# A two-layer vision tower on one core: the attention stage's instruction order rewritten in rounds, and fewer rank instructions in its second stage

## The chip, the cores and the metric

The kernel runs on one core of a Trainium2 chip. The metric is the device time of one execution in microseconds (us); lower is better. A core has five engines that run their own instruction lists and meet at semaphores: TensorE (PE, matmuls and transposes; its weight loads are shown apart as PEld), VectorE (DVE), ScalarE (ACT), GpSimd (POOL) and SyncE (SP, which here only issues DMAs).

## The reference, cut to what matters

64 images are cut into patches; an image gives 196 tokens of 64 values. Then come, each added to its input:

```
h = patches @ W + b                                   # 196 tokens x 64
q = LN(h) @ Wq (8 heads); k, v shared by all heads    # v is re-read as (196, 64) from its (64, 196) memory order
h += Wo @ reshape(softmax(q k^T / sqrt(8)) v)         # the context is re-read as (512, 196)
h += mixture(LN(h))       # 8 experts; a token keeps its 2 best gates, ties to the lower index; softmax over these
y = LN(h); z = linear attention (8 heads; softmax of q over 4 ranks, of k over the tokens) + y
h += z + MLP(LN(z))
y = LN(h); h += y + FFN(y) * w   only for the 97 tokens of an image with the largest router weight w
```

## The kernel before, in words

The images go in 32 pairs, in two stages one after the other. **Stage 1** (`body1` of each engine) makes the tokens and the attention; **stage 2** (`body2`) does the experts, the linear attention, the MLP and the routed FFN. Nothing of stage 2 starts on TensorE before the last pair has left stage 1 (`pe.wait_ge(S["wo_added"], NP)`).

In each stage every engine runs a loop over iterations `i` (`run_lagged`), and the body is a list written out by hand: `at(lag, step, ...)` emits `step` for pair `j = i - lag`. The list of an engine is the order of its queue; what crosses engines is semaphore waits at the head of the steps. Each engine counts its lags by itself, so only differences of lag on one engine mean anything.

Steps of stage 1 for a pair, in the order of the data. An image pair has four units `u` (image, half of the rows); a unit has eight heads.

- `load_x` (SP), `spread_x` (POOL, four copies), `tok_part` (PE, 16 matmuls in four calls), `store_tok` (ACT).
- `h0_turn` (PE), `attn_stats` (DVE), `rstd_pow` (POOL), `attn_apply` (DVE), `turn_a` (PE), `store_xt` (ACT), `v_mm` (PE), `store_v` (DVE), and `write_v`, `read_v` through DRAM (SP).
- `g_mm` 0 and 1 (PE) and `store_g` 0 to 3 (ACT): the query side for all heads.
- `scores` 0 to 7 (PE, two a unit), `neg_max` (DVE, 16), `exps` (ACT, 16 steps of two activations that also sum), into banks 2 to 5 that `slot_banks` hands out in turn by the list `SLOTS`.
- `turn_probs` (PE, 16 steps of four transposes, alternately to banks 1 and 6), `store_probs` (bank 1 by DVE, bank 6 by ACT).
- `weigh_v`, `store_pv` (DVE), `turn_ctx` (PE), `normalise` (DVE, with the sums inverted by `invert_sums`), once a unit and all in bank 7; `write_ctx`, `read_ctx` through DRAM (SP).
- `out_proj` 0 to 3 (PE), `add_attention` (DVE), `h1_turn` (PE), `store_h1` (ACT).

On TensorE these steps use the array in four shapes. `g_mm` and `scores` contract over 64 rows and the upper and lower half of the array work side by side (**row tiles**). All transposes use the **whole array**. `tok_part`, `weigh_v` and `out_proj` give 64 output rows a matmul, and the left and right half work side by side (**column tiles**). `v_mm` uses **quarters** (64 by 64).

Steps of stage 2 that the change touches: `gate_scores` and `gate_weights` (DVE) with `gate_ranks` (POOL) between them rank the eight gates of a token; `rank_ties` and `rank_tokens` (DVE) count for each token how many router weights are larger (or equal and earlier); `k_max` (DVE), `k_exp` (ACT), `k_norm` (DVE), `l1_kt` (PE) make the softmax of k over the tokens and turn it; `store_m` (DVE) keeps the small matrix that is built from it.

Line numbers: L605 is every matmul (helper `mm`), L1313 every DVE tensor-tensor (helper `tt`); L767 is `turn_probs`, L1115 `exps`, L1433 every layer norm's apply, L1417 and L1421 its statistics, L1647 `rank_ties`, L1656 `rank_tokens`, L455 the POOL's power.

Of the kernel before, what the change touches and what calls it, by code (L numbers as in the profile page):

```python
# [20 lines left out]
ALU = mybir.AluOpType  # L21
# [19 lines left out]
EPS = 1e-5  # L41

# [53 lines left out]
def vit_tower(nc, a, out):  # L96
    B = a["x"].shape[0]
    NP = B // 2
    with ExitStack() as ctx:
# [101 lines left out]
        tied = sb("tied", [CH, G, EXPERTS, EXPERTS])  # L201
# [23 lines left out]
        kmax, ksum, krec = sb("kmax", [32, 2]), sb("ksum", [32, 2]), sb("krec", [32, 2])  # L225
# [30 lines left out]
        sems("xm_t xm_hi xm_split gate_ready gate_link gate_rank gate_exp comb_ready comb_stored cb_ready cb_stored ff1_ready "  # L256
# [27 lines left out]
        SLOTS = ["q0", "q1", "q2", "q3", "q4", "q5", "g0", "q6", "g1", "q7"]  # L284
# [75 lines left out]
        def _(sp):  # L360
# [68 lines left out]
        def _(pool):  # L429
            k = 0  # L430
            for t, v in ((ident, 0.0), (ident2, 0.0), (tie_tok, 1.0), (tie_exp, 1.0), (half, -0.5), (eps, EPS), (pick, 0.0)):
                nc.gpsimd.memset(t[:], v).then_inc(S["consts_ready"], 1)
                k += 1
# [66 lines left out]
            def body1(i, live):  # L500

                def at(lag, step, *args):
                    if live(lag):
                        step(i - lag, *args)

                at(1, spread_x, 3)
                at(1, rstd_pow, "a")
                at(0, spread_x, 0)
                at(0, spread_x, 1)
                at(0, spread_x, 2)  # L510
# [3 lines left out]

            def gate_ranks(j):

                pool.wait_ge(S["gate_link"], GATE_LINKS * j + 5)
                nc.gpsimd.tensor_tensor(tied[:, :, :, :], tied[:, :, :, :],
                                        tie_exp[:, :, :].unsqueeze(1).to_broadcast([CH, G, EXPERTS, EXPERTS]),
                                        ALU.mult).then_inc(S["gate_rank"], 1)  # L520
                pool.wait_ge(S["gate_rank"], 2 * j + 1)
                nc.gpsimd.tensor_tensor(above[:, :, :, :], above[:, :, :, :], tied[:, :, :, :],
                                        ALU.add).then_inc(S["gate_rank"], 1)
# [41 lines left out]
            def body(i, live):  # L565
# [19 lines left out]
                at(0, gate_ranks)  # L585
# [5 lines left out]
        def _(pe):  # L591
# [226 lines left out]
            def body1(i, live):  # L818
# [10 lines left out]
                at(3, turn_probs, 3, 2)
                at(3, turn_probs, 3, 3)  # L830
                at(2, scores, 1)
                at(2, scores, 2)
                at(3, turn_ctx, 2)
# [4 lines left out]
                at(2, turn_probs, 0, 0)  # L838
                at(2, turn_probs, 0, 1)
                at(1, h0_turn)  # L840
                at(3, weigh_v, 3)
                at(2, scores, 3)
                at(2, turn_probs, 0, 2)
                at(3, turn_ctx, 3)
                at(2, turn_probs, 0, 3)
                at(2, scores, 4)
                at(2, turn_probs, 1, 0)
                at(2, weigh_v, 0)
                at(1, turn_a)
                at(2, scores, 5)  # L850
                at(2, turn_probs, 1, 1)
                at(2, turn_ctx, 0)
                at(2, turn_probs, 1, 2)
                at(1, v_mm)
                at(1, g_mm, 0)
                at(2, turn_probs, 1, 3)
                at(2, turn_probs, 2, 0)
                at(2, scores, 6)
                at(2, turn_probs, 2, 1)
                at(2, weigh_v, 1)  # L860
                at(4, out_proj, 0)
                at(4, out_proj, 1)
                at(2, turn_probs, 2, 2)
                at(2, turn_probs, 2, 3)
                at(1, g_mm, 1)
                at(2, scores, 7)
                at(2, turn_ctx, 1)
                at(2, turn_probs, 3, 0)
                at(1, scores, 0)
# [223 lines left out]
        def _(act):  # L1093
# [58 lines left out]
            def body1(i, live):  # L1152
# [5 lines left out]
                at(2, store_g, 2)  # L1158
                at(2, store_g, 3)
# [4 lines left out]
                at(2, exps, 0, 1)  # L1164
                at(3, store_probs, 3, 3)
                at(5, store_h1)
                at(2, exps, 0, 2)
                at(2, exps, 0, 3)
                at(2, exps, 1, 0)
                at(2, exps, 1, 1)  # L1170
                at(1, store_tok)
                at(2, store_probs, 0, 1)
                at(2, store_probs, 0, 3)
                at(2, exps, 1, 2)
                at(2, exps, 1, 3)
                at(2, exps, 2, 0)
                at(1, store_xt)
                at(2, exps, 2, 1)
                at(2, store_probs, 1, 1)
                at(2, exps, 2, 2)  # L1180
                at(2, exps, 2, 3)
                at(2, store_probs, 1, 3)
                at(1, store_g, 0)
                at(1, store_g, 1)
                at(2, store_probs, 2, 1)
                at(2, exps, 3, 0)
                at(2, exps, 3, 1)
                at(2, store_probs, 2, 3)
# [120 lines left out]
        def _(dve):  # L1309
# [192 lines left out]
            def body1(i, live):  # L1502
# [11 lines left out]
                at(2, neg_max, 1, 0)
                at(2, neg_max, 1, 1)
                at(2, store_probs, 0, 0)
                at(1, attn_stats)
                at(3, store_pv, 3)
                at(2, neg_max, 1, 2)
                at(2, store_probs, 0, 2)  # L1520
                at(3, normalise, 3)
                at(2, neg_max, 1, 3)
                at(1, attn_apply)
                at(2, neg_max, 2, 0)
                at(2, invert_sums, 0)
                at(2, store_probs, 1, 0)
                at(2, neg_max, 2, 1)
                at(2, store_pv, 0)
                at(2, neg_max, 2, 2)
                at(2, neg_max, 2, 3)  # L1530
                at(2, store_probs, 1, 2)
                at(2, normalise, 0)
                at(2, invert_sums, 1)
                at(1, store_v)
                at(2, invert_sums, 2)
                at(2, store_probs, 2, 0)
                at(2, neg_max, 3, 0)
                at(2, neg_max, 3, 1)
                at(2, store_pv, 1)
                at(2, store_probs, 2, 2)  # L1540
                at(2, neg_max, 3, 2)
                at(2, normalise, 1)
                at(2, neg_max, 3, 3)
                at(1, neg_max, 0, 0)
                at(2, store_probs, 3, 0)
                at(4, add_attention)
                at(1, neg_max, 0, 1)
# [13 lines left out]
            def gate_scores(j):  # L1561
# [9 lines left out]
                L.mark(tt(above[:, :, :, :], other, own, ALU.is_gt))  # L1571
                L.mark(tt(tied[:, :, :, :], other, own, ALU.is_equal))

            def gate_weights(j):
# [3 lines left out]
                dve.wait_ge(S["gate_rank"], 2 * j + 2)  # L1578
# [230 lines left out]
```

## Time and profile before

| what | value |
|---|---|
| time, median of 3 runs | 1953.56 us (1950.2 to 1954.52) |
| the profiled execution's own time | 1950.02 us |
| its span, first to last instruction | 1948.3 us |
| busy: PE, DVE, ACT, POOL | 93%, 79%, 69%, 52% |
| granted TensorE clock, mean | 0.967 |

The span is what the trace shows; the time of the same execution is 1.7 us more. Matmuls are pipelined and their ends are modelled, so that one's end lies behind the next one's start; a step's cost on PE is read from start to start.

### The profile page before, as it was taken

The page shows a single profiled execution, that of the slowest core. Times are in us where ns is not written, and L with a number is a line of the kernel's source. Part 1 is how long each engine was busy: PE and PEld are TensorE (multiplying, and loading weights), DVE is VectorE, ACT ScalarE, POOL GpSimd, SP SyncE. Part 2 cuts the span into 40 slices and gives each one's busy share as a digit, 9 for nine tenths or more (in the row PEclk, how much of TensorE's full clock was granted, in tenths as well). Part 3 has the DMA queues.
Part 4 walks back from the last instruction along what each step waited for, and adds up shares of the span by engine and source line. Part 5 has one row for each costly group of instructions (what it writes and reads, how often), then busy time and mean ns, then how long its engine had stood idle before and what let it go on. Part 6 is the DMA issues. An engine that isn't in the chain of part 4 may idle for free.

```text
span 1948.3 us, 43171 instructions
## 1 busy us (share of the span) xinstructions
PE 1815.7 (93%) x14156; PEld 1267.8 (65%) x14156; DVE 1540.3 (79%) x5031; ACT 1336.0 (69%) x3834; POOL 1019.4 (52%) x1042
## 2 busy tenths in 40 slices
PE   3899999999999999999879999999999999999976
PEld 3566666666666666666546676766667677666755
DVE  6477677777767776777648999999999999999984
ACT  0576777676767767766646777777777777777752
POOL 3554454355445544544046666766666676666642
PEclk7799999999999999999989999999999999999985
DMA  7266545554655565453200000000000000000000
GB/s 109 46 115 118 110 97 114 110 107 97 120 111 101 107 115 112 97 115 85 80 2 1 4 5 5 4 6 5 4 6 6 5 4 5 6 4 5 6 5 7
DMA packets 138780, 105.20 MB, mean 54 GB/s; under 512 B 45184, under 2 KB 125888, under 8 KB 138560
## 3 DMA queue, kind: packets, MB, share of 16 engines
q1 hardware_dynamic: 131376, 101.32, 26.8%
q10 hardware_dynamic: 7184, 1.14, 0.6%
q8 instruction: 115, 1.88, 0.4%
q14 instruction: 105, 0.86, 0.2%
HBM read 70.31 MB, written 32.11 MB: 53 GB/s over the span
## 4 chain that ended last, share of the span: by engine, by line
PE 63%; DVE 26%; issue 4%; POOL 4%; ACTq 1%; ACT 1%; DMA 1%; POOLq 0%; DVEq 0%; SPq 0%
PE bank L605 46%; PE bank L767 11%; DVE prob_t L1433 4%; DVE prob_t L1656 4%; DVE x_parts L1313 3%; POOL prob L530 3%; PE bank L789 3%; DVE prob_t L1647 2%; DVE prob L1558 2%; DVE kl L1313 2%; DVE n L1433 1%; DVE ctx_sb L1313 1%; PE bank L719 1%; DVE st L1417 1%; ACTq L1097 1%
## 5 line engine op out<-in xcount | busy, mean ns | idle before, releaser
L1115 ACT ACTIVATE prob<-bank,nmax 98x196 f32<-98x196 f32 x1024 | 423.3, 430 | 76.4 <-DVE nmax L1448 54.3
L497 POOL COPY hid<-x_sb 64x1568 f32<-64x1568 f32 x128 | 390.3, 3050 | 139.4 <-DVE y_a L1433 105.5
L1199 ACT ACTIVATE hid<-bank,b_c 128x392 f32<-128x392 f32 x512 | 278.9, 584 | 98.2 <-PE bank L605 96.9
L1448 DVE TENSOR_REDUCE nmax<-bank 98x2 f32<-98x392 f32 x512 | 277.3, 558 | 85.2 <-PE bank L605 84.6
L767 PE MATMUL bank<-ident,prob 98*98 98x98 f32 x2048 | 246.1, 253 | 0.3 <-ACT prob L1115 0.3
L1126 ACT ACTIVATE prob_t<-bank 98x392 f32<-98x392 f32 x256 | 127.9, 500 | 171.8 <-PE bank L767 171.6
L767 PEld LDWEIGHTS bank<-ident,prob 98*98 98x98 f32 x2048 | 182.8, 127 | 78.5 <-issue 76.4
L605 PE MATMUL bank<-x_a,g_sb 64*98 64x196 f32 x2048 | 224.5, 343 | 2.5 <-ACT prob L1115 1.5
L1115 ACT ACTIVATION_READ_ACCUMULATOR prob<-bank,nmax 98x1 f32 x1024 | 216.6, 211 | 0.0
L1459 DVE COPY prob_t<-bank 98x392 f32<-98x392 f32 x256 | 142.9, 558 | 92.3 <-PE bank L767 88.7
L605 PE MATMUL bank<-x_parts,w_hi 128*128 128x392 f32 x512 | 197.8, 386 | 0.4 <-ACT hid L1199 0.3
L605 PE MATMUL bank<-hid,w_t 128*64 128x392 f32 x1024 | 196.8, 505 | 0.6 <-ACT hid L1199 0.6
L605 PE MATMUL bank<-prob_t,v_tok 98*64 98x392 f32 x1024 | 195.4, 502 | 1.1 <-DVE ctx_sb L1313 0.9
L605 PEld LDWEIGHTS bank<-x_a,g_sb 64*98 64x98 f32 x2048 | 156.1, 162 | 53.5 <-issue 26.9
L453 POOL TENSOR_TENSOR ve_a<-mv_a,eps 98x4 f32<-98x4 f32 x32 | 6.4, 201 | 345.7 <-DVE mv_a L1421 345.7
L605 PE MATMUL bank<-x_parts,w_lo 128*128 128x392 f32 x512 | 174.6, 341 | 0.0
L530 POOL TENSOR_TENSOR prob<-prob 128x392 f32<-128x392 f32 x96 | 107.5, 1120 | 126.6 <-DVE prob L1558 118.9
L455 POOL TENSOR_TENSOR rstd<-ve,half 98x4 f32<-98x4 f32 x128 | 133.1, 1040 | 10.0
L605 PEld LDWEIGHTS bank<-x_parts,w_hi 128*128 128x128 f32 x512 | 96.5, 189 | 50.8 <-issue 45.1
L1482 DVE COPY ctx_t<-bank 128x392 f32<-128x392 f32 x128 | 72.2, 564 | 58.2 <-PE bank L605 58.2
L605 PEld LDWEIGHTS bank<-prob_t,v_tok 98*64 98x64 f32 x1024 | 65.0, 136 | 64.3 <-issue 54.4
L605 PEld LDWEIGHTS bank<-hid,w_t 128*64 128x64 f32 x1024 | 62.1, 136 | 62.5 <-issue 53.0
(241 smaller groups left out, 3919.1 us busy)
## 6 DMA issues: line engine op xcount, KB each, us to landing
x_sb<-in_x_dram SPq DMA_DIRECT2D x192, 196.0 KB, 5.1
ctx_scratch<-ctx_sb SPq DMA_DIRECT2D x128, 196.0 KB
ctx_r<-ctx_scratch SPq DMA_DIRECT2D x64, 392.0 KB, 3.5
v_scratch<-v_lin SPq DMA_DIRECT2D x32, 98.0 KB, 2.2
v_tok<-v_scratch SPq DMA_DIRECT2D x64, 49.0 KB
out_dram<-ctx_sb SPq DMA_DIRECT2D x64, 49.0 KB
hid<-in_L_ffn_W_dram SPq DMA_DIRECT2D x1, 512.0 KB
hid<-in_L_ffn_W_dram ACTq DMA_DIRECT2D x1, 512.0 KB
```

Of the source, the lines that this page charges most:

```text
L455: nc.gpsimd.tensor_tensor(rstd[n][:, :], ve[n][:, :], half[:, :], ALU.pow).then_inc(S[f"pow_{n}"], 1)
L497: nc.gpsimd.tensor_copy(dst, src[:, :, :, HALF_PX * half:HALF_PX * (half + 1)])\
L530: nc.gpsimd.tensor_tensor(prod[:, 0, :], prod[:, 0, :], prod[:, ep, :], ALU.add).then_inc(S["prod_sum"], 1)
L605: return nc.tensor.matmul(o, l, r, start=start, stop=stop)
L767: last = nc.tensor.transpose(bank[PT_BANK[t % 2]][0:CH, q * CH:(q + 1) * CH], p[:, 4 * hh + q, tc * CH:(tc + 1) * CH], ident[0:CH, 0:CH])
L1115: last = nc.scalar.activation(prob[c][0:CH, n * TOK:(n + 1) * TOK], bank[b][0:CH, i * TOK:(i + 1) * TOK], ACT.Exp, bias=nmax[c][:, n:n + 1 ...
L1126: nc.scalar.activation(prob_t[c][0:CH, q * 4 * CH:(q + 1) * 4 * CH], bank[6][0:CH, 0:4 * CH], ACT.Copy).then_inc(S["pt_act"], 1)
L1199: nc.scalar.activation(hid[:, ep % 2, q % 4, :], bank[q % 2][:, 0:PAIR], ACT.Relu, bias=b1_c[:, q:q + 1]).then_inc(S["relu_done"], 1)
L1313: return V.tensor_tensor(o, x, y, op)
L1433: last = V.tensor_scalar(o, x, mv[n][:, g, 0:1], rstd[n][:, g:g + 1], ALU.subtract, ALU.mult)
L1448: V.tensor_reduce(nmax[c][:, n:n + 3:2], bank[slot_banks("q", j, s // 2)[k % 2]][0:CH, 0:PAIR].rearrange("p (n t) -> p n t", n=2), AX_X, A ...
L1459: V.tensor_copy(prob_t[c][0:CH, q * 4 * CH:(q + 1) * 4 * CH], bank[1][0:CH, 0:4 * CH]).then_inc(S["pt_dve"], 1)
```

## The change

Stage 1: the lists of PE, ACT, DVE, POOL and SP are put in another order, with other lags, and `SLOTS` puts `g0` and `g1` after the eight scores. No step of stage 1 changes in itself. Stage 2: the token rank is one instruction a group instead of two (difference against a tie constant of 0 or of the negative smallest normal number, with the count accumulated); the gate ranks use the same constant, two DVE instructions as before and no POOL instruction; the softmax of k is not normalised before it is turned, but its two sums are inverted and applied in `store_m`.

```diff
-        SLOTS = ["q0", "q1", "q2", "q3", "q4", "q5", "g0", "q6", "g1", "q7"]
+        SLOTS = ["q0", "q1", "q2", "q3", "q4", "q5", "q6", "q7", "g0", "g1"]
...
-for t, v in ((ident, 0.0), (ident2, 0.0), (tie_tok, 1.0), (tie_exp, 1.0), (half, -0.5), (eps, EPS), (pick, 0.0)):
+for t, v in ((ident, 0.0), (ident2, 0.0), (tie_tok, TIE), (tie_exp, TIE), (half, -0.5), (eps, EPS), (pick, 0.0)):
...
+    at(5, rstd_pow, "a")
+    at(4, spread_x, 0)
+    at(4, spread_x, 1)
+    at(4, spread_x, 2)
+    at(4, spread_x, 3)
...
+    at(4, turn_probs, 2, 0)
+    at(4, turn_probs, 2, 1)
+    at(4, turn_ctx, 0)
+    at(2, h0_turn)
+    at(4, turn_probs, 2, 2)
+    at(4, turn_probs, 2, 3)
+    at(4, weigh_v, 1)
+    at(4, turn_probs, 3, 0)
+    at(4, turn_probs, 3, 1)
+    at(3, g_mm, 0)
+    at(3, g_mm, 1)
+    at(4, turn_ctx, 1)
+    at(3, scores, 0)
+    at(3, scores, 1)
+    at(2, turn_a)
+    at(4, turn_probs, 3, 2)
+    at(4, turn_probs, 3, 3)
+    at(4, weigh_v, 2)
+    at(2, v_mm)
+    at(3, turn_probs, 0, 0)
+    at(3, turn_probs, 0, 1)
+    at(4, turn_ctx, 2)
+    at(3, scores, 2)
+    at(3, scores, 3)
+    at(3, turn_probs, 0, 2)
+    at(3, turn_probs, 0, 3)
+    at(5, out_proj, 0)
+    at(5, out_proj, 1)
     at(5, out_proj, 2)
+    at(4, weigh_v, 3)
     at(5, out_proj, 3)
+    at(3, turn_probs, 1, 0)
+    at(3, turn_probs, 1, 1)
+    at(4, turn_ctx, 3)
+    at(3, scores, 4)
+    at(3, scores, 5)
     at(5, h1_turn)
+    at(3, turn_probs, 1, 2)
+    at(3, turn_probs, 1, 3)
+    at(3, weigh_v, 0)
     at(1, tok_part, 0, 2)
     at(1, tok_part, 2, 4)
     at(1, tok_part, 4, 6)
     at(1, tok_part, 6, 8)
+    at(3, scores, 6)
+    at(3, scores, 7)
...
+    at(2, store_xt)
+    at(3, exps, 0, 1)
+    at(3, exps, 0, 2)
+    at(3, exps, 0, 3)
+    at(3, store_probs, 0, 1)
+    at(3, exps, 1, 0)
+    at(3, exps, 1, 1)
+    at(3, store_probs, 0, 3)
+    at(3, exps, 1, 2)
+    at(3, exps, 1, 3)
+    at(3, store_probs, 1, 1)
+    at(3, exps, 2, 0)
+    at(3, exps, 2, 1)
+    at(5, store_h1)
+    at(3, exps, 2, 2)
+    at(3, exps, 2, 3)
+    at(1, store_tok)
+    at(3, store_probs, 1, 3)
+    at(3, store_probs, 2, 1)
+    at(3, exps, 3, 0)
+    at(3, exps, 3, 1)
+    at(3, store_probs, 2, 3)
     at(3, exps, 3, 2)
     at(3, exps, 3, 3)
     at(3, store_probs, 3, 1)
+    at(2, store_g, 0)
+    at(2, store_g, 1)
+    at(2, store_g, 2)
+    at(2, store_g, 3)
     at(2, exps, 0, 0)
     at(3, store_probs, 3, 3)
...
+    at(3, neg_max, 1, 0)
+    at(3, neg_max, 1, 1)
+    at(3, store_probs, 0, 2)
+    at(3, neg_max, 1, 2)
+    at(3, neg_max, 1, 3)
+    at(4, store_pv, 3)
+    at(3, invert_sums, 0)
+    at(3, store_probs, 1, 0)
+    at(5, add_attention)
+    at(4, normalise, 3)
+    at(3, neg_max, 2, 0)
+    at(3, neg_max, 2, 1)
+    at(3, invert_sums, 1)
+    at(3, neg_max, 2, 2)
+    at(3, neg_max, 2, 3)
+    at(3, store_probs, 1, 2)
+    at(3, store_pv, 0)
+    at(3, neg_max, 3, 0)
+    at(3, neg_max, 3, 1)
+    at(3, store_probs, 2, 0)
+    at(3, normalise, 0)
+    at(3, store_probs, 2, 2)
+    at(3, neg_max, 3, 2)
+    at(3, neg_max, 3, 3)
+    at(1, attn_stats)
+    at(3, store_pv, 1)
+    at(3, invert_sums, 2)
+    at(1, attn_apply)
+    at(3, store_probs, 3, 0)
+    at(3, normalise, 1)
+    at(3, invert_sums, 3)
+    at(2, neg_max, 0, 0)
+    at(2, neg_max, 0, 1)
     at(3, store_probs, 3, 2)
     at(2, neg_max, 0, 2)
     at(2, neg_max, 0, 3)
+    at(3, store_pv, 2)
+    at(1, store_v)
+    at(2, store_probs, 0, 0)
     at(3, normalise, 2)
...
 def l1_kt(j):
-    wait_apart(pe, S["pe_waits"], S["l1_klink"], KLINKS * (j + 1))
+    pe.wait_ge(S["l1_kexp"], j + 1)
+    pe.wait_ge(S["l1_qlink"], QLINKS * j + 1)
...
-    L.mark(tt(above[:, :, :, :], other, own, ALU.is_gt))
-    L.mark(tt(tied[:, :, :, :], other, own, ALU.is_equal))
+    L.link(tt(above[:, :, :, :], other, own, ALU.subtract))
+    L.mark(tt(above[:, :, :, :], above[:, :, :, :],
+              tie_exp[:, :, :].unsqueeze(1).to_broadcast([CH, G, EXPERTS, EXPERTS]), ALU.is_gt))
...
-    V.reciprocal(krec[:, :], ksum[:, :]).then_inc(S["l1_klink"], 1)
-    dve.wait_ge(S["l1_klink"], KLINKS * j + 2)
-    tt(kl[:, :, :], kl[:, :, :], krec[:, :].unsqueeze(2).to_broadcast([32, 2, TOK]),
-       ALU.mult).then_inc(S["l1_klink"], 1)
+    for m in range(2):
+        V.reciprocal(krec[32 * m:32 * m + 32, :], ksum[:, m:m + 1]).then_inc(S["l1_klink"], 1)
...
+    dve.wait_ge(S["l1_klink"], KLINKS * (j + 1))
     for m in range(2):
-        V.tensor_copy(m_bd[32 * m:32 * m + 32, m, :],
-                      bank[5][32 * m:32 * m + 32, 384:384 + C]).then_inc(S["l1_mts"], 1)
+        r = slice(32 * m, 32 * m + 32)
+        V.tensor_scalar(m_bd[r, m, :], bank[5][r, 384:384 + C], krec[r, 0:1], None,
+                        ALU.mult).then_inc(S["l1_mts"], 1)
...
+def rank_tokens(j):
     dve.wait_ge(S["l3_wis"], j + 1)
     for g in range(G):
         c, m = g // 2, g % 2
         V.scalar_tensor_tensor(out=tie_w[:, g, :], in0=w_b[:, m * TOK:(m + 1) * TOK], scalar=w_i[:, g:g + 1],
+                               in1=tie_tok[:, c, :], op0=ALU.subtract, op1=ALU.is_gt,
                                accum_out=rank_w[:, g:g + 1]).then_inc(S["l3_rank"], 1)
+def select_tokens(j):
+    dve.wait_ge(S["l3_rank"], 5 * j + 4)
     at_least(dve, S["l3_mul"], j)
     V.scalar_tensor_tensor(out=w_sel[:, :], in0=rank_w[:, :], scalar=KEEP - 0.5, in1=w_i[:, :],
                            op0=ALU.is_lt, op1=ALU.mult).then_inc(S["l3_rank"], 1)
...
-    at(5, rank_ties)
+    at(5, rank_tokens)
     at(2, norm_apply, "4")
     at(3, norm_apply, "5")
     at(1, weigh, 0)
     at(2, lo_l1)
     at(1, weigh, 1)
-    at(5, rank_tokens)
+    at(5, select_tokens)
...
-    at(0, gate_ranks)
```

The lists of PE, ACT, DVE and POOL stand above as they are after the change; SP's is reordered in the same way. Among the new lags: on TensorE `scores` follows `tok_part` by two iterations where it was one (for `scores` 0, none).

## Rows read from the trace of the kernel before

**Rows 1.** Windows over the span: length, busy (instructions) of PE, PEld, DVE, ACT, POOL; clock; DMA share, GB/s

```profile
80.00:960.00 880.00, 879.13 (x7586) 586.26 (x7584) 639.72 (x1559) 627.92 (x2483) 403.72 (x181) 1.00 0.53 105
1000.00:1870.00 870.00, 816.64 (x5897) 591.78 (x5896) 805.62 (x3151) 661.18 (x1250) 553.56 (x784) 1.00 0.02 5
```

**Rows 2.** Chain that ended last, in order of time (start us, us, instruction): one step per pair

```profile
153.76 2.80 PE bank L605 x32
...
915.61 2.80 PE bank L605 x32
...
974.88 2.90 PE bank L605 x16
...
1178.04 2.70 DVE prob_t L1656 x8
...
1862.05 2.70 DVE prob_t L1656 x8
```

**Rows 3.** Timeline of PE in stage 1 (start us, us, line, operation, out<-in, count)

```profile
506.45 0.88 PE L767 MATMUL bank<-ident,prob 98*98 98x98 f32 x8
507.25 0.91 PE L605 MATMUL bank<-x_a,g_sb 64*98 64x196 f32 x8
508.10 0.54 PE L767 MATMUL bank<-ident,prob 98*98 98x98 f32 x4
508.57 1.54 PE L605 MATMUL bank<-prob_t,v_tok 98*64 98x392 f32 x8
...
518.42 1.57 PE L605 MATMUL bank<-x_a,g_sb 64*98 64x196 f32 x16
519.93 0.32 PE L789 MATMUL bank<-ident,ctx_t 128*98 128x128 f32 x1
```

**Rows 4.** Timeline of DVE in stage 1

```profile
500.65 1.36 DVE L1433 TENSOR_SCALAR y_a<-bank,mv_a,rstd_a 98x128 f32<-98x128 f32 x4
501.93 0.56 DVE L1448 TENSOR_REDUCE nmax<-bank 98x2 f32<-98x392 f32 x1
...
502.51 0.51 DVE L1459 COPY prob_t<-bank 98x392 f32<-98x392 f32 x1
...
505.70 0.68 DVE L1313 TENSOR_TENSOR ctx_sb<-bank,rsum 98x512 f32<-98x512 f32 x1
...
524.51 0.63 DVE L1417 BATCH_NORM_STATS2 st_a<-bank 98x6 f32<-98x64 f32 x4
```

**Rows 5.** Timeline of POOL in stage 1

```profile
525.92 1.01 POOL L455 TENSOR_TENSOR rstd_a<-ve_a,half 98x4 f32<-98x4 f32 x1
```

**Rows 6.** Timeline of ACT in stage 1

```profile
503.50 0.49 ACT L1104 ACTIVATE x_a<-bank 128x392 f32<-128x392 f32 x1
503.87 0.43 ACT L1115 ACTIVATE prob<-bank,nmax 98x196 f32<-98x196 f32 x1
...
504.67 0.52 ACT L1126 ACTIVATE prob_t<-bank 98x392 f32<-98x392 f32 x1
```

**Rows 7.** Waits, 1200 to 1800 us: total us, times, longest us

```profile
PE bank L941 <- DVE kl L1313: 14.7, 21, 0.7
PE bank L605 <- DVE x_parts L1313: 10.9, 21, 0.5
...
PE bank L605 <- POOL prob L530: 7.4, 21, 0.4
```

**Rows 8.** Timeline of DVE in stage 2

```profile
1428.38 1.39 DVE L1647 SCALAR_TENSOR_TENSOR prob_t<-prob_t,w_i,tie_tok 98x196 f32<-98x196 f32 x4
```

**Rows 9.** Timeline of POOL in stage 2

```profile
1428.91 1.06 POOL L455 TENSOR_TENSOR rstd<-ve,half 98x4 f32<-98x4 f32 x1
```

**Rows 10.** Groups by line and form, DVE, 1200 to 1800 us: count, busy us, mean ns, idle before

```profile
L1656 DVE SCALAR_TENSOR_TENSOR prob_t<-prob_t,w_i 98x196 f32<-98x196 f32 x84 | 56.1, 722 | 0.0
...
L1647 DVE SCALAR_TENSOR_TENSOR prob_t<-prob_t,w_i,tie_tok 98x196 f32<-98x196 f32 x88 | 30.6, 412 | 0.0
...
L1313 DVE TENSOR_TENSOR kl<-kl,krec 32x392 f32<-32x392 f32 x21 | 23.1, 1102 | 0.7
```

More of the change, by code:

```diff
@@ L41 @@
 EPS = 1e-5
+TIE = -float(np.finfo(np.float32).tiny)
 POOL_NORMS = "m3"
@@ L200, in vit_tower @@
         above = sb("above", [CH, G, EXPERTS, EXPERTS])
-        tied = sb("tied", [CH, G, EXPERTS, EXPERTS])
         rank_e = sb("rank_e", [CH, G, EXPERTS])
@@ L224, in vit_tower @@
         kl = sb("kl", [32, 2, TOK])
-        kmax, ksum, krec = sb("kmax", [32, 2]), sb("ksum", [32, 2]), sb("krec", [32, 2])
+        kmax, ksum, krec = sb("kmax", [32, 2]), sb("ksum", [32, 2]), sb("krec", [64, 1])
         k_t = sb("k_t", [CH, G, 32])
@@ L403, in at @@
                         step(i - lag, *args)
+                at(0, load_x, 0)
+                at(3, read_v, 1)
                 at(4, read_ctx, 1)
+                at(0, load_x, 1)
                 at(3, write_ctx, 0)
-                at(2, write_v)
-                at(3, read_v, 1)
                 at(3, write_ctx, 1)
-                at(0, load_x, 0)
+                at(3, read_ctx, 0)
+                at(1, write_v)
                 at(2, read_v, 0)
-                at(3, read_ctx, 0)
                 at(3, write_ctx, 2)
-                at(0, load_x, 1)
                 at(3, write_ctx, 3)
@@ L504, in at @@
                         step(i - lag, *args)
[L506 to L510, printed above, removed]
+                at(5, rstd_pow, "a")
[3 more added lines that the diff above has]
+                at(4, spread_x, 3)
             pool.wait_ge(S["setup_done"], idx["w1_3"] + 1)
             run_lagged(pool, NP, DEPTH1, body1)
[L515 to L523, printed above, removed]
             def sum_experts(j, ep):
@@ L559, in route @@
                 pool.wait_ge(S["l3_t"], j + 1)
-                pool.wait_ge(S["l3_rank"], 9 * j + 9)
+                pool.wait_ge(S["l3_rank"], 5 * j + 5)
                 nc.gpsimd.tensor_tensor(o_t[:, :, :], o_t[:, :, :],
@@ L822, in at @@
                         step(i - lag, *args)
-                at(3, turn_probs, 3, 1)
+                at(4, turn_probs, 2, 0)
[26 more added lines that the diff above has]
+                at(5, out_proj, 1)
                 at(5, out_proj, 2)
+                at(4, weigh_v, 3)
                 at(5, out_proj, 3)
-                at(3, weigh_v, 2)
-                at(5, h1_turn)
[L829 to L833, printed above, removed]
+                at(3, turn_probs, 1, 0)
[3 more added lines that the diff above has]
+                at(3, scores, 5)
+                at(5, h1_turn)
+                at(3, turn_probs, 1, 2)
+                at(3, turn_probs, 1, 3)
+                at(3, weigh_v, 0)
                 at(1, tok_part, 0, 2)
@@ L837, in body1 @@
                 at(1, tok_part, 6, 8)
[L838 to L869, printed above, removed]
+                at(3, scores, 6)
+                at(3, scores, 7)
             run_lagged(pe, NP, DEPTH1, body1)
@@ L1162, in body1 @@
                 at(3, store_probs, 3, 1)
+                at(2, store_g, 0)
+                at(2, store_g, 1)
+                at(2, store_g, 2)
+                at(2, store_g, 3)
                 at(2, exps, 0, 0)
-                at(2, exps, 0, 1)
                 at(3, store_probs, 3, 3)
[L1166 to L1188, printed above, removed]
             run_lagged(act, NP, DEPTH1, body1)
@@ L1234, in router_bias @@
                 act.wait_ge(S["l3_w"], j + 1)
-                at_least(act, S["l3_rank"], 9 * j)
+                at_least(act, S["l3_rank"], 5 * j)
                 nc.scalar.activation(w_b[:, :], bank[7][0:CH, 0:PAIR], ACT.Identity,
@@ L1509, in body1 @@
+                at(1, attn_stats)
[7 more added lines that the diff above has]
+                at(2, neg_max, 0, 1)
                 at(3, store_probs, 3, 2)
                 at(2, neg_max, 0, 2)
-                at(3, invert_sums, 3)
                 at(2, neg_max, 0, 3)
+                at(3, store_pv, 2)
@@ L1513, in body1 @@
+                at(1, store_v)
+                at(2, store_probs, 0, 0)
                 at(3, normalise, 2)
[L1514 to L1547, printed above, removed]
             run_lagged(dve, NP, DEPTH1, body1)
@@ L1577, in gate_weights @@
                 L.k = 5
-                dve.wait_ge(S["gate_rank"], 2 * j + 2)
+                L.wait()
                 L.link(V.tensor_reduce(rank_e[:, :, :], above[:, :, :, :], AX_X, ALU.add))
@@ L1647, in rank_ties @@
                     V.scalar_tensor_tensor(out=tie_w[:, g, :], in0=w_b[:, m * TOK:(m + 1) * TOK], scalar=w_i[:, g:g + 1],
-                                           in1=tie_tok[:, c, :], op0=ALU.is_equal, op1=ALU.mult)\
-                        .then_inc(S["l3_rank"], 1)
-            def rank_tokens(j):
-                for g in range(G):
-                    c, m = g // 2, g % 2
-                    dve.wait_ge(S["l3_rank"], 9 * j + g + 1)
-                    V.scalar_tensor_tensor(out=tie_w[:, g, :], in0=w_b[:, m * TOK:(m + 1) * TOK], scalar=w_i[:, g:g + 1],
-                                           in1=tie_w[:, g, :], op0=ALU.is_gt, op1=ALU.add,
+                                           in1=tie_tok[:, c, :], op0=ALU.subtract, op1=ALU.is_gt,
                                            accum_out=rank_w[:, g:g + 1]).then_inc(S["l3_rank"], 1)
-                dve.wait_ge(S["l3_rank"], 9 * j + 8)
+            def select_tokens(j):
+                dve.wait_ge(S["l3_rank"], 5 * j + 4)
                 at_least(dve, S["l3_mul"], j)
```

6 lines of the change are left out of this document (1 added, 5 removed).

## The prediction

> **What bounds the kernel now.** First the windows over the span. In stage 1 TensorE is busy for all but 0.87 of 880 us, at the full clock, while DVE, ACT and POOL are busy for 73%, 71% and 46%; in stage 2 TensorE is busy for 816.64 of 870 us, DVE for 805.62 [rows 1]. So stage 1 is TensorE's own list of instructions and nothing else: only a cheaper list shortens it, and any wait that a new order brings is added in full. Stage 2 has 53.36 us of TensorE idle, and the question is who causes it.
>
> Then the chain that ended last, which passes the same step once a pair. `tok_part` comes at 153.76 and, 27 pairs later, at 915.61: 28.217 us a pair in stage 1. `rank_tokens` of two pairs 24 apart stands at 1178.04 and 1862.05: 28.50 us in stage 2 [rows 2]. In a period of 28.50 the idle share of stage 2 is 53.36/870 × 28.50 = 1.75 us. The waits name it: TensorE stands before `l1_kt` (L941) 14.7/21 = 0.70 us a pair for `k_norm`, before `lo_l1` 10.9/21 = 0.52 us for a DVE write of x_parts, before `moe_out` 7.4/21 = 0.35 us for POOL's sum [rows 7]. The other 0.18 is small waits, among them that for the gates.
>
> **Stage 1: what a shorter list saves.** No instruction goes; what changes is which steps stand side by side. The timeline of TensorE, read from start to start, gives the price of a change of shape. A `scores` alone (row tiles) takes 508.10 − 507.25 = 0.85 us, two in a row 519.93 − 518.42 = 1.51: the second costs 0.66, so starting a run of row tiles costs 0.19. A `turn_probs` alone takes 0.47, two 0.80: a whole-array run starts at 0.14 [rows 3]. `weigh_v` after a transpose is taken at 0.15 for its run, an estimate between those two. An iteration of the old list has 26 runs (12 whole, 8 row, 5 column, 1 quarter), one of the new list 18 (8, 5, 4, 1). Gone are 4 × 0.14 + 3 × 0.19 + 1 × 0.15 = 1.28 us. Without any wait the period is 28.217 − 1.28 = 26.94.
>
> **Stage 1: does the data come in time?** I laid the new TensorE list out with these prices (two `turn_probs` 0.80, two `scores` 1.51, `weigh_v` 1.47, `v_mm` 0.5, `turn_ctx` 0.5) and followed, step by step, what each must wait for on the new DVE and ACT lists. Most steps have slack, `g_mm` 1, `scores` 0 and 1 and `weigh_v` 1 only about 0.1. One step has none: `turn_probs` 0,0, after `v_mm` in the second round. Ahead of it lies this chain, which begins when `turn_ctx` 0 ends:
>
> - DVE: `normalise` 0 (0.60 from start to start), `store_probs` 2,2 (0.48), `neg_max` 3,2 and 3,3 (0.94) [rows 4];
> - `attn_stats`, which now stands just ahead of `attn_apply`, and its power on POOL: 526.93 − 524.51 = 2.42 [rows 4, 5]. Before, other DVE work filled that wait;
> - DVE: `attn_apply` 1.28, `store_probs` 3,0 0.48, `normalise` 1 0.60, one `invert_sums` 0.11, `neg_max` 0,0 0.56 [rows 4];
> - ACT: the first `exps` 0.80, `store_probs` 3,3 0.40, `store_xt` 0.37, the second `exps` 0.90 with its read-out [rows 6].
>
> The sum is 9.94, with five handovers of 0.05 (an estimate: the gaps inside these rows) 10.2. TensorE has 9.8 us of its own list between `turn_ctx` 0 and `turn_probs` 0,0. So it waits 0.4 a round of the loop, and the wait also comes before a run that it had to start anyway. Bounds: nothing (one handover or one DVE copy less hides it), and 1.0 (if `store_xt`, which needs `turn_a` of this iteration, is late too). I take 0.45. Period: 26.94 + 0.45 = 27.39, that is 0.82 less than before.
>
> `SLOTS` and the five-deep lags also move the ends. `scores` follow `tok_part` one iteration later, so after the last `tok_part` the pipe is longer. Before, the last `tok_part` starts at 915.61 and stage 1's chain ends at 974.88 + 2.90 = 977.8, so emptying takes 62 us [rows 2]; the new list, laid out with the same prices without the steps that are missing there, takes 79, 16 more after rounding, and its start is about 5 shorter, as two iterations hold no `scores` (both estimates). SP's list is in another order too; its transfers (a share of 0.53 of the DMA engines [rows 1]) have an iteration of slack each, so I cost it at nothing; cover gone would show as a wait before `out_proj` or `weigh_v`. POOL's four copies move behind the power; `tok_part` asks for them a whole iteration later, nothing too. Stage 1: −27 × 0.82 + 16 − 5 = **−11 us**.
>
> **Stage 2.** `k_norm` loses its multiply (1102 ns [rows 10]) and keeps two reciprocals, and TensorE no longer waits for them: `l1_kt` needs only `exp` and a DVE step of the same round that ends earlier. The 0.70 wait goes. What is moved: the factor goes into `store_m`, two small DVE instructions that were copies and stay as long; they wait for `krec`, written a full step earlier. Late next is nothing on this path; if `k_exp` on ACT were late, the wait would come back under ACT's name.
>
> The gate ranks lose their two POOL instructions. `gate_ranks` gone takes the DVE–POOL–DVE handover out of the gate, so the small gate waits shrink; `moe_out` waits for POOL's sum, and POOL, with two instructions fewer and busy for 64% [rows 1], comes to it earlier: I take its 0.35 as gone, between 0 and 0.35. The gate's second DVE instruction now waits for the first, 0.12 more on DVE, which has room.
>
> `rank_tokens`: before, four ties (1.39 us at this place [rows 8]; 412 ns each on average) and later four counts of 722 ns; after, four instructions with the same two inputs at the ties' place [rows 10]. DVE loses 4 × 722 ns = 2.9 us, 1.1 with `k_norm`, of 805.62/870 × 28.50 = 26.4 us a pair. But the chain to `lo_l1` (the sum after the linear attention, norm 5's statistics, the ranks, norm 5's apply, `weigh` 0, `lo_l1`) runs through the ranks at their place, which stays as long. Its 0.52 stays in my forecast. One price is unknown: a counting instruction at this place. Below: 0.35 as the ties here; above: 0.72 as the counts at their old place. It is nearest to the ties, the same operands beside the same work, so I take 0.35; the other end is rival C.
>
> What the row shows: the ties ran 1428.38 to 1429.77 and POOL's power on SBUF 1428.91 to 1429.97, and the four were not stretched [rows 8, 9]. The Trainium skill (SBUF — State Buffer, Who interferes with whom) says that a DVE instruction with two SBUF inputs contends with a GpSimd instruction that reads SBUF, and that the one to issue first holds the pair for its whole length. By it the ranks here would be held by the power, up to 1.06 us; the trace shows this for wide POOL work beside the counts (722 ns) and not here. The sum by the rule is rival C.
>
> Idle falls from 1.75 to 0.52: 1.23 a pair; with the matmul starts that an idle TensorE pays again (an estimate of 0.1) 1.3. Over 30 pairs 39, with the leaner ends 2 more: **−41 us**.
>
> **Sum.** The profiled execution took 1950.0 (the median of the runs stands 3.5 above it). 1950 − 11 − 41 = **1898**. Its own range 1885 to 1915: stage 1 without or with twice the wait moves it by 12, the small waits of stage 2 by 6.
>
> **Rivals.**
>
> - **A, the forecast**: 0.48.
> - **B, more comes off.** The 0.45 wait in stage 1 doesn't arise (−12), and with DVE 4 us a pair lighter the lists shift so that `lo_l1` isn't waited for either: another 0.52 + 0.2 over 30 pairs (−22). 1950 − 23 − 63 = 1864. For it: 0.4 is less than the error of a chain of thirteen terms. Against: the order ahead of `lo_l1` is the same. 0.22.
> - **C, the rank is held at its new place.** 4 × (722 − 412) = 1.24 a pair [rows 10] on the chain to `lo_l1`, which ends last: period 28.5 − 1.3 + 1.1 to 1.24 = 28.3, stage 2 −11 at best. 1950 − 11 − 11 = 1928. For it: the wide norm work of POOL lies close by. Against: rows 8 and 9. 0.17.
> - **D, runs cost nothing in themselves.** If the 0.14 to 0.19 is a price of the step that follows, and not of the change of shape, the 1.28 is not there: 27 × 1.28 = 35 of the gain is not there: 1933. For it: only single against pair was seen. 0.06.
> - **E, slower: every round stalls.** The first place has 0.45, and the other four rounds wait for DVE and ACT in the same way (`neg_max`, `exps`, `store_probs` in turn). Against: there the lists leave slack in my layout. The longer ends cost 11 and stage 2 gives 41, so the whole is slower than before where the waits pass 1.28 + 30/27 = 2.4 us a pair, 0.48 a round. At 0.55 a round, 2.75: 27 × 1.47 + 11 − 41 = +10, 1960. 0.07.
>
> **How the numbers follow.** Chances: A to D are faster, 0.93; of E 0.05 slower and 0.02 within 0.2% (about what a measurement of this kernel can tell from no change). The range holds A, B and C: 1862 to 1932, which leaves out D and E.
>
> **What would show it.** Stage 1: the period from `tok_part` to `tok_part` (27.4; 26.9 for B; 28 and more for E), a wait of 0.4 before `turn_probs` on TensorE for ACT's prob; pairs of `turn_probs` at 0.80. Stage 2: a period of 27.1 to 27.2, no row for L941 behind DVE, the x_parts wait at 0.5, ranks of 0.35 each; in C they are 0.7 and the x_parts wait is above 1.5. I am wrong if the stage-1 period is over 28 or if another wait has come up in front of TensorE in stage 2.

## The result, and the profile after

| | before | after |
|---|---|---|
| median | 1953.25 us (4 runs) | 1904.88 us (1902.24 to 1908.26, 4 runs) |
| profiled execution, its span | 1950.02, 1948.3 | 1906.48, 1904.8 |

The ratio is 0.9756, with a 95% interval of 0.9735 to 0.9776. The forecast was 1898 us, in a range of 1862 to 1932.

The windows over the span after the change (length, busy of PE, PEld, DVE, ACT, POOL, clock, DMA share, GB/s), and then the chain that ended last, in order of time:

```profile
80.00:960.00 880.00, 863.42 (x7706) 600.78 (x7702) 640.58 (x1578) 616.25 (x2521) 406.34 (x181) 1.00 0.56 106
...
1000.00:1850.00 850.00, 825.30 (x5954) 603.25 (x5954) 738.05 (x3087) 664.46 (x1255) 517.63 (x736) 0.98 0.02 5
```

```profile
146.82 5.62 PE bank L594 x56
...
367.00 5.63 PE bank L594 x56
...
965.27 2.89 PE bank L594 x16
...
1150.58 5.11 PE bank L594 x40
...
1798.57 5.11 PE bank L594 x40
```

The first two rows of the chain stand 8 pairs apart: stage 1 takes 220.18/8 = 27.52 us a pair, where it took 28.22 [rows 2]. The last two stand 24 pairs apart: 27.00 in stage 2, where it was 28.50. Stage 1 ends at 965.27 + 2.89 = 968.2 instead of 977.8, so it gave 9.6 us; the rest of the span fell from 970.5 to 936.6, so stage 2 gave 33.9. Forecast were 11 and 41.

The waits of stage 1 (150 to 900 us) and of stage 2 (1150 to 1750 us) after the change (total us, times, longest), and the ranks in the groups by line of DVE in stage 2:

```profile
DVE y_a L1423 <- POOL rstd_a L455: 22.4, 27, 0.8
...
PE bank L756 <- ACT prob L1105: 7.1, 27, 0.3
```

```profile
POOL prob L520 <- DVE prob L1548: 74.0, 23, 3.2
...
PE bank L594 <- DVE x_parts L1303: 11.4, 22, 0.5
```

```profile
L1638 DVE SCALAR_TENSOR_TENSOR prob_t<-prob_t,w_i,tie_tok 98x196 f32<-98x196 f32 x88 | 31.3, 411 | 0.0
```

In stage 1 TensorE now waits once an iteration, 0.26 us at `turn_probs`, behind DVE's 0.83 us wait for the power. In stage 2 two of the three rows of [rows 7] are gone, `l1_kt` behind `k_norm` and `moe_out` behind POOL; the third, x_parts, is 11.4/22 = 0.52 as before. A rank takes 411 ns, what a tie took at this place [rows 10]. In place all of this is as forecast; in size the idle row in stage 1 is 0.26 where 0.4 was given, and the period of stage 2 is 27.00 where 27.1 to 27.2 was given. Which edit did it is another matter.

### The profile page after: what moved, and what is told of

Same layout as the page of the kernel before. It is cut to its first block, busy times and chain, and to the rows that moved or that the text cites. A ratio compares the mean times of both kernels' runs of the same rounds, so it can differ in the third digit from the quotient of the medians.

```text
span 1904.8 us, 43012 instructions
## 1 busy us (share of the span) xinstructions
PE 1786.5 (94%) x14156; PEld 1277.1 (67%) x14156; DVE 1446.7 (76%) x4903; ACT 1313.7 (69%) x3834; POOL 975.8 (51%) x978
## 4 chain that ended last, share of the span: by engine, by line
PE 73%; DVE 14%; ACT 6%; issue 3%; POOL 2%; ACTq 1%; DMA 1%; DVEq 0%; POOLq 0%; SPq 0%
PE bank L594 57%; PE bank L756 9%; ACT prob L1105 3%; PE bank L778 3%; DVE prob_t L1423 3%; POOL hid L497 1%; PE bank L708 1%; DVE ctx_sb L1303 1%; DVE x_parts L1303 1%; DVE y_a L1423 1%; DVE n L1423 1%; DVE prob L1548 1%; ACTq L1087 1%; DVE nmax L1438 1%; DVE prob_t L1449 1%
## 5 line engine op out<-in xcount | busy, mean ns | idle before, releaser
L1438 DVE TENSOR_REDUCE nmax<-bank 98x2 f32<-98x392 f32 x512 | 262.6, 555 | 102.1 <-PE bank L594 102.1
L1105 ACT ACTIVATION_READ_ACCUMULATOR prob<-bank,nmax 98x1 f32 x1024 | 231.6, 226 | 0.0
L756 PE MATMUL bank<-ident,prob 98*98 98x98 f32 x2048 | 221.5, 251 | 9.1 <-ACT prob L1105 8.9
L756 PEld LDWEIGHTS bank<-ident,prob 98*98 98x98 f32 x2048 | 177.2, 128 | 69.1 <-ACT prob L1105 41.6
L594 PE MATMUL bank<-x_a,g_sb 64*98 64x196 f32 x2048 | 202.4, 336 | 1.9 <-ACT prob L1105 1.4
L1116 ACT ACTIVATE prob_t<-bank 98x392 f32<-98x392 f32 x256 | 131.8, 515 | 69.5 <-PE bank L756 69.5
L1423 DVE TENSOR_SCALAR prob_t<-ctx_sb,mv,rstd 98x128 f32<-98x128 f32 x256 | 112.2, 496 | 1.0 <-POOL rstd L455 1.0
```

The source lines that it names most:

```text
L594: return nc.tensor.matmul(o, l, r, start=start, stop=stop)
L756: last = nc.tensor.transpose(bank[PT_BANK[t % 2]][0:CH, q * CH:(q + 1) * CH], p[:, 4 * hh + q, tc * CH:(tc + 1) * CH], ident[0:CH, 0:CH])
L1105: last = nc.scalar.activation(prob[c][0:CH, n * TOK:(n + 1) * TOK], bank[b][0:CH, i * TOK:(i + 1) * TOK], ACT.Exp, bias=nmax[c][:, n:n + 1 ...
L1116: nc.scalar.activation(prob_t[c][0:CH, q * 4 * CH:(q + 1) * 4 * CH], bank[6][0:CH, 0:4 * CH], ACT.Copy).then_inc(S["pt_act"], 1)
L1423: last = V.tensor_scalar(o, x, mv[n][:, g, 0:1], rstd[n][:, g:g + 1], ALU.subtract, ALU.mult)
L1438: V.tensor_reduce(nmax[c][:, n:n + 3:2], bank[slot_banks("q", j, s // 2)[k % 2]][0:CH, 0:PAIR].rearrange("p (n t) -> p n t", n=2), AX_X, A ...
```

## The experiments

Four kernels take one part of the change each, on the kernel before. **s1_only** has the new lists and `SLOTS`, nothing of stage 2; **knorm_only**, **rank_only** and **gate_only** have one part of stage 2, with its lines of the diff above.

> The kernel before with the new lists and slots of stage 1 and nothing of stage 2. If the two halves of the change don't touch each other, it shows what stage 1 alone gives: period 27.5 us instead of 28.2 from tok_part to tok_part, stage 2 at 28.50, and 8 to 11 us less in all (ratio 0.994 to 0.996). If stage 2 also lives off the new end of stage 1 (other fill, other clock at its start), the time differs from that by more than 3 us and the difference lies between 975 and 1090 us.

Measured: 1945.98 us, ratio 0.9958 (0.9941 to 0.9974), period 27.52. Stage 1 alone gives some 8 us.

> The kernel before with only the softmax of k left unnormalised until store_m. Forecast's account (each edit takes away the wait that it stands in): the 0.70 us wait of TensorE before l1_kt goes, those for x_parts (0.52) and for POOL's sum (0.35) stay; period of stage 2 about 27.8, 20 to 22 us less. Rival (the waits at l1_kt and at moe_out are both the lateness of DVE's whole list behind lo_l1, and any 1 us taken out there serves both): the wait for POOL's sum shrinks too, period about 27.4, 30 us less.

Measured: 1926.3 us, ratio 0.9860 (0.9843 to 0.9877), stage-2 period 27.66. Its waits of TensorE:

```profile
PE bank L605 <- DVE x_parts L1314: 10.3, 20, 0.5
PE bank L605 <- POOL prob L530: 7.0, 20, 0.4
```

The row for `l1_kt` is gone, the other two stay at 0.52 and 0.35, as the forecast's account has it. It brings more than that account gives: 0.84 us a pair where the row said 0.70, and 28 us where 20 to 22 were expected.

> The kernel before with only the token rank in one pass. Forecast's account: rank_tokens' 2.9 us of DVE lay off the path, so no wait goes: 0 to 3 us less, period 28.4 to 28.5, the L941 wait still 0.7. Rival (DVE's lateness): k_max, k_exp, k_norm and the last weigh steps all come 2 to 3 us earlier, so the waits at l1_kt and at moe_out go though k_norm keeps its multiply and POOL its gate ranks: period about 27.3, 30 to 36 us less. By the port rival of the prediction the four ranks take 0.7 us each instead of 0.35.

Measured: 1908.24 us, ratio 0.9764 (0.9747 to 0.9781). Its only wait of TensorE, and two rows of its chain, 24 pairs apart, which give the stage-2 period of 26.95:

```profile
PE bank L606 <- DVE x_parts L1314: 10.8, 21, 0.5
```

```profile
1156.36 5.11 PE bank L606 x40
...
1803.19 5.11 PE bank L606 x40
```

`k_norm` still multiplies here and POOL still ranks the gates, and yet both waits are gone: 46 us (by the profiled executions 41), all that stage 2 gained in the whole change (33.9) and more, from the part that I had costed at nothing. Even the rival had expected only 30 to 36.

> The kernel before with only the gate ranks without POOL. Forecast's account: POOL, two instructions lighter, comes to its sums earlier, so TensorE's 0.35 us wait for POOL's sum before moe_out goes, and the small gate waits with it: period 28.0, 12 to 16 us less. Rival (POOL's sum is late because DVE's weigh step is late): the wait for POOL's sum stays, only what the gate itself waited for goes: 0 to 5 us less.

Measured: 1959.2 us, ratio 1.0013 (0.9995 to 1.0031), period 28.50: nothing. Its waits of TensorE, and of POOL:

```profile
PE bank L930 <- DVE kl L1302: 13.3, 19, 0.7
PE bank L594 <- DVE x_parts L1302: 10.5, 21, 0.5
PE bank L594 <- POOL prob L520: 6.7, 19, 0.4
```

```profile
POOL prob L520 <- DVE prob L1547: 59.8, 19, 3.1
```

All three waits stand as before. POOL's row says why: it is idle 3.1 us a pair ahead of its sum, waiting for DVE's `weigh`. Two instructions fewer on an engine that waits make nothing earlier.

**s1_rank** joins the new stage 1 with the rank alone.

> The kernel before with the new stage 1 and the one-pass token rank, without the edits to the softmax of k and to the gate ranks. If the rank alone carries stage 2 (it took 46 us by itself) and the halves add up, 1898 to 1901 us, that is 4 to 6 us below the whole change: stage-2 period 27.0 and no wait at l1_kt. If the two other edits are needed beside it, 1905 or more.

Measured: 1898.71 us, ratio 0.9717 (0.9703 to 0.9732), the product of the parts (0.9958 × 0.9764 = 0.9723). Beside the rank, the edits to k and to the gates add nothing to the period: 27.03 without them, 27.00 with them. The kernel without them is even the faster one, 1898.71 against 1904.88 for the whole change, and the 95% intervals of their ratios don't overlap. The 6 us lie where stage 2 fills and empties, not in its period; the last section has the rows.

**apply_later** exchanges two neighbours on DVE in the changed kernel:

```diff
-                at(1, attn_apply)
                 at(3, store_probs, 3, 0)
+                at(1, attn_apply)
                 at(3, normalise, 1)
```

> The changed kernel with two neighbours on DVE exchanged in stage 1: store_probs 3,0 goes before attn_apply, into DVE's 0.8 us wait for the power. Theory of the prediction (TensorE waits at turn_probs 0,0 on the chain through DVE's idle wait for rstd_a): the chain loses 0.48, the wait of 0.26 to 0.3 goes, period of stage 1 27.5 to 27.2, 8 us less than the whole change. Rival (that wait is ACT's own queue, store_probs 3,3 and store_xt ahead of the second exps): period stays 27.5.

Measured: 1889.93 us, ratio 0.9676 (0.9656 to 0.9697). Two rows of its chain, 8 pairs apart, give a period of stage 1 of 27.07:

```profile
147.17 5.63 PE bank L594 x56
...
363.75 5.62 PE bank L594 x56
```

The wait in front of `turn_probs` fell from 0.26 a pair to 0.2 us in 20 pairs together, and DVE's wait for the power halved:

```profile
PE bank L756 <- ACT prob L1105: 0.2, 1, 0.2
```

```profile
DVE y_a L1423 <- POOL rstd_a L455: 8.0, 20, 0.4
```

The exchange is worth 0.45 us a pair, more than the 0.26 that TensorE's row shows; the weight loads' wait for the same ACT writes fell from 34.1/27 = 1.26 to 18.2/20 = 0.91 us a pair as well. The chain through DVE's idle wait is the cause.

**rank_late** moves `rank_tokens` in the changed kernel:

```diff
-                at(5, rank_tokens)
                 at(2, norm_apply, "4")
                 at(3, norm_apply, "5")
                 at(1, weigh, 0)
                 at(2, lo_l1)
                 at(1, weigh, 1)
+                at(5, rank_tokens)
                 at(5, select_tokens)
```

> The changed kernel with rank_tokens moved behind lo_l1 and weigh 1, to just before select_tokens. Theory (the x_parts wait of 0.52 us a pair is the chain through the ranks and norm 5 to lo_l1): that wait goes, period of stage 2 27.0 to 26.5, 14 us less than the whole change. Rival (1.4 us more between lo_l1 and k_max bring the l1_kt or the moe_out wait back, or the wide POOL work stretches the ranks to 0.7 there): period 26.9 or more.

Measured: 1908.73 us, ratio 0.9767 (0.9751 to 0.9783), period 27.43: the rival. Its waits of TensorE, and then one pair's timeline of DVE and of POOL at the new place:

```profile
PE bank L594 <- POOL prob L520: 7.0, 20, 0.4
PE bank L708 <- DVE ctx_sb L1303: 3.6, 20, 0.2
```

```profile
1415.37 0.41 DVE L1638 SCALAR_TENSOR_TENSOR prob_t<-prob_t,w_i,tie_tok 98x196 f32<-98x196 f32 x1
...
1415.71 1.75 DVE L1638 SCALAR_TENSOR_TENSOR prob_t<-prob_t,w_i,tie_tok 98x196 f32<-98x196 f32 x1
...
1417.39 0.87 DVE L1638 SCALAR_TENSOR_TENSOR prob_t<-prob_t,w_i,tie_tok 98x196 f32<-98x196 f32 x1
```

```profile
1414.90 1.36 POOL L477 TENSOR_TENSOR prob_t<-centred,rstd_m 98x256 f32<-98x256 f32 x2
1416.22 1.02 POOL L520 TENSOR_TENSOR prob<-prob 128x392 f32<-128x392 f32 x1
1417.21 0.84 POOL L543 TENSOR_TENSOR x3b<-x,bo_b 98x256 f32<-98x256 f32 x1
```

The x_parts wait is gone, as the theory says, but the same four instructions take 863 ns each here instead of 411: one of them lasts 1.75 us while POOL's wide instructions run. And with DVE later behind `lo_l1`, POOL's sum is late again and the `moe_out` wait of 0.35 is back; a wait of 0.18 for a DVE write of ctx_sb is new.

**split_run** and **split_two** ask what a run of another shape costs. The first moves one `tok_part` ahead of `turn_probs` 1,2:

```diff
                 at(5, h1_turn)
+                at(1, tok_part, 0, 2)
                 at(3, turn_probs, 1, 2)
                 at(3, turn_probs, 1, 3)
                 at(3, weigh_v, 0)
-                at(1, tok_part, 0, 2)
```

> The changed kernel with one call of tok_part (0 to 2) moved in front of turn_probs 1,2, so that an iteration has one column run and one whole-array run more and the same steps. Theory (starting a run of another shape costs 0.14 to 0.19): stage-1 period up by 0.28 to 0.34, from 27.52 to 27.8, 8 to 9 us more than the whole change. Rival (the price belongs to the step, not to the change of shape): 27.5, no change.

Measured: 2017.82 us, ratio 1.0319 (1.0298 to 1.0341). The first row of TensorE's waits, 300 to 850 us:

```profile
PE bank L594 <- ACT h L1136: 32.8, 17, 2.2
```

The experiment missed its question. `tok_part` shares a bank with `h1_turn` and must wait until ACT has run `store_h1`: 1.9 us a pair that has nothing to do with shapes. It shows that three steps between the two were cover. The row is not the whole price: the time rose by 113 us, some 4 us a pair. The granted clock, 1.00 in the changed kernel from 300 to 850 us, has a mean of 0.94 there in this one, and 0.60 in the 5 us from 312 to 317, right behind one of these waits; how much of the 4 us the lower clock takes, no run parts. The second moves steps that wait for nothing:

```diff
                 at(3, turn_probs, 0, 2)
-                at(3, turn_probs, 0, 3)
                 at(5, out_proj, 0)
                 at(5, out_proj, 1)
+                at(3, turn_probs, 0, 3)
                 at(5, out_proj, 2)
```

> The changed kernel with out_proj 0 and 1 moved between turn_probs 0,2 and 0,3, steps whose data lie ready: one whole-array run and one column run more in an iteration, nothing else. Theory (a run's start costs 0.14 to 0.19 and it stands on the path outside the stalled chain): period of stage 1 from 27.52 to 27.80 to 27.84, 8 us more than the whole change. Rival (the price goes with the step, or hides in the wait at turn_probs 0,0): 27.52.

Measured: 1910.23 us, ratio 0.9772 (0.9758 to 0.9787). Its chain:

```profile
146.58 5.62 PE bank L594 x56
...
174.39 5.62 PE bank L594 x56
```

The period is 27.81, 0.28 or 0.29 above the changed kernel's 27.52, with the same steps and the same waits of TensorE. That is the price of one whole-array run and one column run (0.14 + 0.15). The whole time rose by 5.4 us, not by the 8 expected: the first `k_max` of stage 2 comes 7.1 later, and the ends of stage 2, where the changed kernel lost time (see below), give some of it back.

**best** is the kernel before with the new stage 1 as in apply_later and the rank alone; **best_gate** and **best_knorm** add one of the other edits to it, so that apply_later is the one with both.

> The kernel before with the new stage 1, its attn_apply one place later (as in apply_later), and in stage 2 the token rank alone. If the measured parts add up: 1898.7 (new stage 1 and rank) less the 0.45 us a pair of apply_later, 12 us: 1884 to 1888, the fastest of all. If the edits to the softmax of k and the gates are worth something once DVE is lighter, it is not below apply_later (1890).

> The kernel of the run best with the gate ranks without POOL added. The whole change began stage 2 some 6 us later than the kernel with new stage 1 and rank alone, with the granted clock at half in two stretches between 1000 and 1040 us. If the gate edit is what does it: 1889 to 1892, with such a stretch in the clock, and the same stage-2 period of 27.0. If not: within 2 us of best.

> The kernel of the run best with the softmax of k unnormalised until store_m added. If this edit is what costs the 6 us at the start of stage 2: 1889 to 1892 with half clock in stretches between 985 and 1040 us, stage-2 period 27.0. If not: within 2 us of best. By the prediction's account (0.70 us a pair for this edit) it would be 20 us below best.

| | us | ratio, 95% interval |
|---|---|---|
| best | 1888.52 | 0.9662 (0.9648 to 0.9677) |
| with the gate edit | 1890.69 | 0.9670 (0.9648 to 0.9693) |
| with the edit of k | 1890.34 | 0.9662 (0.9644 to 0.9680) |
| with both (apply_later) | 1889.93 | 0.9676 (0.9656 to 0.9697) |

The four can't be told apart: beside the rank, the other two edits are worth nothing here, neither a gain nor a loss. The 12 us that I expected from `s1_rank` to `best` came out as 10.

## Why the prediction was right, and which step of it was not

**Stage 1, the shorter list.** Right in mechanism and size. The 1.28 us for eight starts of runs are borne out by `split_two` (0.28 for two starts). Without the wait the period is 27.07 where I had 26.94: the prices were 0.13 short over an iteration of 27.

**Stage 1, the wait.** Right in place and cause. In size too, 0.45 forecast and 0.45 taken away by `apply_later`, but so close a hit is luck: it is the small difference of two long sums, and the forecast's own bounds were 0 and 1.0. The idle row on TensorE (0.26) is smaller than what its cause costs.

**Stage 1, the ends.** 9.6 us in all against 11. The 27 periods from the `tok_part` at 148.12 us to the last at 891.82 gave 18.2 (22 forecast), the start is 5.6 shorter (5), and the emptying, 76.3 for 62.2, is 14 longer (16).

**Stage 2, the sum.** 1.50 us a pair against 1.3. Over 24 pairs between two rows of the chain (1178.04 to 1862.05 us before, 1150.58 to 1798.57 after) TensorE is busy for 642.82 of 684.01 us and for 635.60 of 647.99, with 4682 matmuls in both. So idle time fell from 1.72 to 0.52 a pair, 1.20 where 1.23 was forecast, and busy time by 0.30, where the forecast had 0.1 for matmul starts, an estimate that it derived from no row. The forecast had too little here; why the same matmuls are busy for less, no run takes apart. The wait for x_parts stayed, as forecast, so rival B's second half fell; its first half fell too, for the wait in stage 1 arose, and only the exchange of `apply_later` took it away. Rival C fell at the place where the ranks were put (411 ns), but its mechanism is real: `rank_late` shows it some steps further on. The −11 that rival C gives stage 2 doesn't follow from its own terms: 0.2 a pair over 30 pairs and 2 at the ends are 8. Rivals D and E fell with `split_two` and the stage-1 period.

**Stage 2, the attribution: the step that failed.** I treated three waits of TensorE as three causes, each belonging to the edit that touches its name, gave `k_norm` 0.70, the gates 0.35 + 0.18 and the ranks nothing: the 2.9 us that DVE loses stand in the prediction without a term in the sum. Measured alone: the ranks 1.55, k 0.84, the gates 0; all three together 1.50. The wait rows name the last instruction ahead, not what made it late. `k_norm` and `weigh` 3 stand on DVE behind the old `rank_tokens` (2.9 us), and `weigh` 3 feeds POOL's sum, so one removal upstream ended both waits. That the sum came out near is luck in this step: the 1.23 us of idle time could go only once, whoever took it away.

The view that says so I had used as a clock only. The chain's shares by line, 1200 to 1700 us, before and then after:

```profile
by line: PE bank L605 24.4%; DVE prob_t L1433 10.5%; DVE prob_t L1656 9.7%; DVE x_parts L1313 7.8%; POOL prob L530 7.8%; issue 7.3%; DVE prob_t L1647 5.0%; DVE prob L1558 4.5%; DVE kl L1313 4.0%; DVE n L1433 3.2%; DVE ctx_sb L1313 3.0%; DVE
```

```profile
by line: PE bank L594 77.2%; DVE prob_t L1423 6.4%; PE bank L708 2.6%; DVE prob L1548 2.2%; DVE n L1423 2.1%; DVE x_parts L1303 2.1%; ACT prob L1200 1.8%; PE bank L875 1.2%; PE bank L931 1.2%; PE bank L997 1.1%; issue 0.8%; PE bank L949 0.7
```

Before, TensorE's matmuls were a quarter of the chain of stage 2, and `rank_tokens` (L1656) stood in it every pair: it was the very row by which I read the period [rows 2]. Though TensorE is busy for 94% of the stage, the DVE lines that the view shows are 48% of the chain: DVE's list set the pace. The 9.7% of 28.5 us is 2.8, the length of `rank_tokens`; the period fell by 1.5 of it, until TensorE's own list took over. After, TensorE's lines are most of the chain, and the same view of rank_only has 76.7% for its matmul line: the rank alone did this.

**The ends of stage 2** are the term that had the wrong sign: the forecast took 30 periods and 2 us of gain at the ends. Read at `k_max` on DVE, 27 of the 31 intervals fell by 1.50, which is 40.5, and stage 2 gave 33.9. The first `k_max` comes 2.7 us later after the end of stage 1, the first interval is 4.0 longer (26.87 for 22.89) and the last 2.3 (27.50 for 25.22); one interval gives 2.4 back. The last section has the rows of the start.

## What to carry to other kernels

Waits of one engine are not separate gains: ask what stands in the queue ahead of each releaser, and read from the chain's shares by line whether one upstream step feeds them all; an edit to the named instruction and an edit upstream then pay once, not twice. On TensorE, count the runs of each array shape in a list that it works through without waits, but check at each regrouped step which engine's dead time (here a power on POOL) now lies bare in its chain, and fill it with a step that is ready. A cheap instruction is cheap at a place: the same rank took 0.41 us beside small POOL work and 0.86 beside wide.

## What the runs showed of the hardware beyond that

The windows 1000 to 1008 and 1024 to 1032 us of the changed kernel, and then the same of s1_only, which differs in stage 2 alone:

```profile
1000.00:1008.00 8.00, 7.21 (x22) 3.85 (x22) 4.09 (x20) 3.34 (x6) 6.29 (x11) 0.50 0.00 0
...
1024.00:1032.00 8.00, 7.96 (x40) 5.61 (x40) 5.34 (x33) 3.82 (x7) 3.72 (x6) 0.58 0.00 1
```

```profile
1000.00:1008.00 8.00, 6.56 (x34) 3.26 (x33) 4.62 (x26) 4.63 (x10) 5.64 (x10) 1.00 0.00 0
...
1024.00:1032.00 8.00, 7.61 (x42) 4.39 (x43) 6.17 (x32) 4.51 (x10) 5.95 (x11) 1.00 0.01 2
```

While stage 2 fills, the granted clock of the changed kernel falls twice to its lower level (1.2 GHz) after having been at the full one (2.4 GHz); in s1_only it stays at the full one from 984 to 1056 us. The counts of matmuls in the brackets fall with it: 22 instead of 34. From the last `tok_part` to the first `select_tokens` the changed kernel took 197.7 us, s1_only 193.9 to the same step, though its stage 2 is the slower one; so the fill lost some 4 us. s1_rank, with the same rank and a clock of 0.86 in its lowest 8 us window after 984 us, took 191.1. TensorE's waits don't explain that difference: from 960 to 1090 us they are 15.4 us in the changed kernel and 16.4 in s1_rank. `best` has such a stretch too, a shorter one, and took 193.7 (0.79 from 1008 to 1024 us). Why the clock falls in one kernel and not in the other, no run here settles.

How much DVE and POOL hold each other up goes here with what POOL runs. Beside the power on 98x4 values (1.06 us) four instructions with two inputs in SBUF ran at 0.35 us from start to start, before the change and after it; POOL's two instructions beside them took little more than elsewhere (0.29 for 0.20 us, 1.06 for 1.01). Beside POOL's tensor-tensor work of 256 to 392 columns one took 1.75 us and the next 0.87 (`rank_late`). The Trainium skill (SBUF — State Buffer, Who interferes with whom) says that the second of the two blocks until the first has finished: the trace agrees for these two beside the wide work, and not for the four beside the power.
